# Counting a graph's edges with narrower one-hot products spread over two stages

## The chip, the cores and the metric

The kernel runs on one core of a Trainium2 chip. The metric is the device time of one execution in microseconds (us), as the median of several runs. The engines are TensorE (PE; its weight loads are shown apart as PEld), VectorE (DVE), ScalarE (ACT), GpSimd (POOL) and SyncE (SP, which here only issues transfers). The on-chip memories are SBUF and PSUM, the latter in eight banks of 512 float32 numbers a partition. Line numbers (L924) are those of the kernel before.

## What is computed

The input is a matrix x of 1250 nodes by 1024 features and a list of 20000 edges, each from a source node to a destination node. The result is x plus a two-layer graph network, plus a linear attention, and then a mixture of experts on top. Cut to what matters here:

```python
xn = layernorm(x)
deg_inv = 1 / maximum(segment_sum(ones, dst, 1250), 1)
def sage(h, W_self, W_neigh, b):
    mean = segment_sum(h[src], dst, 1250) * deg_inv[:, None]
    return h @ W_self + mean @ W_neigh + b
gnn = sage(relu(sage(xn, ...)), ...)
# mix: q and two (k, v) pairs from xn, silu(.) + 0.5, each head normalised; the product of the two
# states k^T v; q @ state; layernorm; @ Wo
x = x + gnn + mix
# ffn: layernorm, router, top 2 of 8 experts (1024 -> 512 -> 1024, gelu), + input, layernorm
x = x + ffn(layernorm(x))
```

The kernel never gathers h[src]. It builds the matrix adj[source, destination] of edge counts once, in float16, and writes the segment sum as a product with it.

## The kernel before, in words

Nodes are in T = 10 tiles of 128 (the last has 98), features in KC = 8 chunks of 128. Every weight and activation is split into a float16 high part and a residual, so a float32-like product is three float16 products (L729 to L731). All engines run their own written-out program and meet at semaphores. The stages, in PE's order: four k/v phases of ten tiles each (two k/v pairs by two halves of 512 features; 40 tiles `kv(g)`), ten tiles of q with the attention output behind them (`q_loop`), ten tiles of Wo, ten z chunks (xn @ W_neigh of the first layer, in `z_body`, L928), eight self chunks (xn @ W_self, transposed, `s_chunk`, L960), eight aggregation chunks (`a_chunk`, z times adj), the second layer, the router and the experts, and the final layernorm. The next stage's weights are loaded by SP and converted to float16 by ACT (high part) and DVE (residual, L1412, two conversions after every second tile of a stage); SP's queue order is a fixed list of batches (L404 to L410).

**From edge list to table.** The edges are sorted by source block (source // 128) into ten buckets, each padded to a multiple of 512 rows, in a DRAM table of 50 groups x 4 tiles x 128 rows. DVE works out each edge's row in the second k/v phase, between its own tile work: membership of each of the ten blocks, a running count along the 160 edges of a partition (a scan for each block, L1508), totals over the partitions by two small PE products (`edge_totals`), offsets, positions (ten products, L1537), their sum over blocks, and the row. `blocks_of_groups` then works out each group's block number, on all partitions, in the third phase. POOL scatters the edges to the table by indirect transfers, one for each of the 160 columns (`place`, L508), seven behind the square root of each tile (`kv`, L499 to L501) from the seventh tile of the second phase on; POOL's root is what DVE's normalising of k waits for, then ACT's high part and DVE's residual `k_lo` (L1685), and PE's state products (L783) come last. In the q loop POOL does a root (L541) and a layernorm root a tile, loads the table to SBUF (`edges`) in the second tile, and in Wo loads x tiles and stores result tiles.

**Counting.** For a group of 512 edges of one source block, DVE writes for each of its four tiles of 128 edges two one-hot matrices by comparing an iota with the edge's two numbers: `src_1h`, 128 wide (L1780), and `dst_1h`, 1250 wide (L1782). PE multiplies them (`group`, L917 to L926), 3 products of 512, 512 and 226 columns a tile, into three PSUM banks. ACT copies the three banks to the one SBUF buffer `counts` (L1275), and DVE reads the group's block number into a register (`value_load`) and adds `counts` to that block's row of adj (L1793). The z stage holds all of it: a z chunk is cut in four parts, and five groups stand behind and between them. z takes banks 6 and 7, so one z chunk waits for the evacuation of the one before (`z_hi` on ACT, `z_lo` on DVE); groups alternate between banks 0 to 2 and 3 to 5.

```python
def add_group(g):
    dve.wait_ge(S["grp_copied"], g + 1)
    if not (isinstance(g, int) and g == 0):
        dve.wait_ge(S["grp_added"], g)
    blk = dve.value_load(block_i[0:1, ds(g, 1)], min_val=0, max_val=T - 1)
    row = adj[:, ds(blk, 1), 0:N].rearrange("p a n -> p (a n)")
    dve.tensor_tensor(row, counts[:], row, ALU.add).then_inc(S["grp_added"], 1)
```

**Self stage.** After the first self chunk PE sums adj over the sources with a matrix of ones (the degree, L978); DVE takes the maximum with one (L1817) and the reciprocal (L1819), and PE turns the row into a column with ten small products (L987) behind the second chunk. ACT evacuates each chunk (L1289), POOL stores it to DRAM and fetches it back for the aggregation, where DVE multiplies by the reciprocal degree. Before the z stage PE waits until all ten Wo tiles are evacuated, and DVE until the table and the cleared adj are there and the last Wo tile is stored.

## Time and profile before

| what | value |
|---|---|
| median of 3 runs (lowest, highest) | 1983.78 us (1983.45, 1984.54) |
| the profiled execution | 1982.28 us |
| its span, first to last instruction | 1980.7 us |
| PE busy | 1805.0 us (91%) |
| PE weight loads busy | 989.6 us (50%) |
| DVE busy | 1090.8 us (55%) |
| ACT busy | 619.4 us (31%) |
| POOL busy | 492.1 us (25%) |
| mean granted TensorE clock | 0.962 of full speed |

The span is what the profile covers; the execution's own time is 1.6 us longer. Busy times of engines overlap, and register, semaphore and transfer-issuing instructions are not counted in them. Matmuls are pipelined: one is shown longer than the time from its start to the next one's, so steps are read from start to start. The stretches named later are cut where PE's work changes: the z stage begins at 722.67, the self stage at 944.90.

### The profile page before, as it was taken

The numbers are of one execution on the slowest core, as the hardware profiler recorded it, in microseconds if no ns is written. First come the engines' busy times: TensorE is split into PE (matmuls) and PEld (weight loads), VectorE is DVE, ScalarE is ACT, GpSimd is POOL, SyncE is SP. The second block draws the span as 40 slices with busy tenths as digits, with TensorE's granted clock in tenths as the row PEclk, the third lists the DMA queues.
The fourth block names the chain that finished last, engine by engine and source line by source line (L and its number), as shares of the span: only waits on it lengthen the run. The fifth ranks groups of instructions, "written<-read, shape, count | busy, mean of one in ns | idle before, by whom it ended". The sixth has DMA issues, their size and how long they took to land. (4 is left out here: it accounts for less than half of the span.)

```text
span 1980.7 us, 30040 instructions
## 1 busy us (share of the span) xinstructions
PE 1805.0 (91%) x10458; PEld 989.6 (50%) x10458; DVE 1090.8 (55%) x1754; ACT 619.4 (31%) x802; POOL 492.1 (25%) x515
## 2 busy tenths in 40 slices
PE   7999999999999999999999999999949999999900
PEld 3454444444555444444555544444426677766600
DVE  6756655555774448888302422233455767677455
ACT  4432223232454003333111112001015556565311
POOL 2221578785221300000000000021221111111066
PEclk9999999999999999999999999999978999999955
DMA  5210202011110530100122111132257888888654
GB/s 219 88 43 22 75 23 63 23 44 47 43 42 1 191 106 3 40 21 21 48 94 100 52 54 42 54 113 89 85 199 277 304 302 291 307 304 305 234 170 148
DMA packets 68673, 232.17 MB, mean 117 GB/s; under 512 B 12448, under 2 KB 12704, under 8 KB 68608
## 3 DMA queue, kind: packets, MB, share of 16 engines
q1 hardware_dynamic: 39600, 141.80, 20.2%
q0 software_dynamic: 29008, 89.48, 13.1%
q8 instruction: 43, 0.70, 0.1%
q14 instruction: 22, 0.18, 0.0%
HBM read 186.96 MB, written 44.29 MB: 117 GB/s over the span
## 5 line engine op out<-in xcount | busy, mean ns | idle before, releaser
L729 PE MATMUL ps<-wslot,act_hi 128*128 128x512 f16 x1280 | 486.0, 380 | 3.9 <-issue 2.4
L730 PE MATMUL ps<-wslot,act_hi 128*128 128x512 f16 x1280 | 485.6, 379 | 0.0
L731 PE MATMUL ps<-wslot,act_lo 128*128 128x512 f16 x1280 | 485.6, 379 | 0.0
L731 PEld LDWEIGHTS ps<-wslot,act_lo 128*128 (+1 forms) x1280 | 125.3, 98 | 151.7 <-issue 1.1
L729 PEld LDWEIGHTS ps<-wslot,act_hi 128*128 (+1 forms) x1280 | 125.4, 98 | 148.7 <-issue 5.5
L730 PEld LDWEIGHTS ps<-wslot,act_hi 128*128 (+1 forms) x1280 | 125.3, 98 | 139.7 <-issue 0.6
L1991 DVE SCALAR_TENSOR_TENSOR wslot<-stage,wslot 128x1024 f16<-128x1024 f32 x128 | 152.9, 1223 | 52.7 <-ACT wslot L1368 52.0
L508 POOL DMA_INDIRECT bucket_rows<-pay,idx x160 | 160.1, 1000 | 47.0 <-issue 45.9
L1108 PE MATMUL ps<-xT_hi,wslot 128*128 128x256 f16 x544 | 149.0, 274 | 0.0
L1109 PE MATMUL ps<-xT_lo,wslot 128*128 128x256 f16 x544 | 148.9, 274 | 0.0
L1110 PE MATMUL ps<-xT_hi,wslot 128*128 128x256 f16 x544 | 148.9, 274 | 0.0
L1412 DVE SCALAR_TENSOR_TENSOR wslot<-stage,wslot 128x1024 f32 (+1 forms) x80 | 104.1, 1343 | 79.3 <-ACT wslot L1148 79.0
L1368 ACT ACTIVATE wslot<-stage 128x1024 f16<-128x1024 f32 x128 | 129.6, 1045 | 42.2 <-DMA stage<-in_weights 42.2
L924 PE MATMUL ps<-dst_1h,src_1h 128*128 128x512 f16 (+1 forms) x600 | 113.4, 340 | 8.6 <-DVE dst_1h L1782 8.6
L1275 ACT ACTIVATE counts<-ps 128x1250 f16<-128x1250 f32 x50 | 60.7, 1213 | 157.5 <-PE ps L924 85.3
L1782 DVE TENSOR_SCALAR dst_1h<-iota_d,edges 128x1250 f16<-128x1250 f16 x200 | 108.7, 544 | 0.5 <-issue 0.5
L501 POOL TENSOR_TENSOR nrm<-ssq,half_pow 128x8 f32<-128x8 f32 x40 | 75.9, 1897 | 111.9 <-DVE ssq L1663 111.4
L1122 PE MATMUL ps<-wslot,gelu_hi 128*128 128x512 f16 x272 | 103.1, 379 | 0.0
L1123 PE MATMUL ps<-wslot,gelu_hi 128*128 128x512 f16 x272 | 103.1, 379 | 0.0
L1124 PE MATMUL ps<-wslot,gelu_lo 128*128 128x512 f16 x272 | 103.1, 379 | 0.0
L1148 ACT ACTIVATE wslot<-stage 128x1024 f32 (+1 forms) x80 | 80.0, 1044 | 53.9 <-DMA stage<-in_weights 29.2
L676 POOL DMA_DIRECT2D moe_rows<-yo x34 | 19.0, 560 | 310.4 <-DVE yo L2002 307.6
(299 smaller groups left out, 2883.8 us busy)
## 6 DMA issues: line engine op xcount, KB each, us to landing
stage<-in_weights SPq DMA_DIRECT2D x208, 512.0 KB, 4.9
moe_rows<-yo POOLq DMA_DIRECT2D x34, 512.0 KB
b_bc<-in_b SPq DMA_DIRECT2D x17, 512.0 KB, 6.1
xin<-in_x SPq DMA_DIRECT2D x10, 512.0 KB, 5.8
xin<-in_x POOLq DMA_DIRECT2D x10, 512.0 KB, 6.2
mixed<-mo POOLq DMA_DIRECT2D x10, 512.0 KB, 3.4
xm<-mixed POOLq DMA_DIRECT2D x10, 512.0 KB, 4.3
y<-yb POOLq DMA_DIRECT2D x10, 512.0 KB, 4.1
```

Of the source, the lines that this page charges most:

```text
L508: pool.indirect_dma_start(out=bucket_rows, out_offset=bass.IndirectOffsetOnAxis(ap=idx[:, n:n + 1].bitcast(U32), axis=0), in_=pay[:, n, :] ...
L729: pe.matmul(ps[:, b, :], lh, w_at(s, pos, 0, 0, 512), start=(pos == 0), stop=False)
L730: pe.matmul(ps[:, b, :], lh, w_at(s, pos, 1, 0, 512), start=False, stop=False)
L731: m = pe.matmul(ps[:, b, :], ll, w_at(s, pos, 0, 0, 512), start=False, stop=(pos == KC - 1))
L924: m = pe.matmul(ps[:, 3 * par + n, 0:w_], src_1h[:, par, t, :], dst_1h[:, par, t, c0:c0 + w_], start=(t == 0), stop=(t == TG - 1))
L1108: pe.matmul(o, w_at(slot, k, 0, f * P, P), rh, start=(k == 0), stop=False)
L1109: pe.matmul(o, w_at(slot, k, 0, f * P, P), rl, start=False, stop=False)
L1110: m = pe.matmul(o, w_at(slot, k, 1, f * P, P), rh, start=False, stop=(k == KC - 1))
L1368: act.activation(wslot[:, 8 * (1 - par) + 4 * j + f, 0, :], t, ACT.Copy, scale=SW)\
L1412: dve.scalar_tensor_tensor(at(1), stage[:, j, :], SW, at(0), ALU.mult, ALU.subtract)\
L1782: m = dve.tensor_scalar(dst_1h[:, par, t, :], iota_d[:], edges[:, ds(col, 1), 1], None, ALU.is_equal)
L1991: dve.scalar_tensor_tensor(at(1), t, SW, at(0), ALU.mult, ALU.subtract)\
```

## The change

Buckets are now (source block, 256 destinations): 10 x 5 = 50, each padded to a multiple of 256 rows. A group is two tiles of 128 edges (TG = 2, GP = 256) and its product 128 x 256; two groups make a pair with one PSUM bank. There are room and loop turns for 128 groups, whatever the edges are. Three pairs go into each z chunk (30 pairs) and the other 34 are spread over the eight self chunks (`self_pairs`); z chunks alternate between banks 4, 5 and 0, 1, pairs use banks 6 and 7. ACT copies a pair, 512 wide, to one of two `counts` buffers, and DVE adds its halves in two narrow adds, each to its own place in adj. DVE's one-hots run two pairs ahead, with four buffers.

Since there are 50 memberships, scans and positions, the sorting on DVE takes the second and the third k/v phase, with membership and running counts in bytes; the bucket number of each group now comes from one comparison and a small PE product (`bucket_row`), as one row on one partition. Only 157 scatters are left (no padding columns): eight behind each root of the fourth phase, three behind each q tile, six behind each of seven Wo tiles but fewer in the last, with the table's load two Wo tiles before the end. The degree product moves behind the self chunks, its column products behind the second aggregation chunk. PE and ACT no longer wait for all Wo evacuations before the first z chunk, but before the second. The third phase's loops (PE, DVE, ACT) and the q and Wo loops of POOL are written out. On SP one more weight batch goes ahead of the bias rows. The weight conversions of the self stage are spread over its chunks.

The core of the diff (declarations, and the old forms of functions shown above, are left out):

```diff
-TG = 4
-GROUPS = 50
+TG = 2
+GP = TG * P
+CH = 256
+CHUNKS = NP // CH
+BUCKETS = T * CHUNKS
+PAIRS = ((E + BUCKETS * (GP - 1)) // GP + 1) // 2
+GROUPS = 2 * PAIRS
 SPP = GROUPS * TG
+Z_PAIRS = 3
...
-SCATTERS = 7
-assert SCATTERS * (3 * T - 6) >= EJ
+PLACED = -(-E // P)
+KV_PLACED = 8 * T
+Q_PLACED = 3 * (T + 3)
+WO_PLACED = 6
+assert KV_PLACED + Q_PLACED + WO_PLACED * (T - 3) >= PLACED > KV_PLACED + Q_PLACED
...
 COLS = [(0, 512), (512, 512), (1024, N - 1024)]
-assert GROUPS >= E // (TG * P) + T and GROUPS == 5 * T
+assert GROUPS <= P and Z_PAIRS * T < PAIRS
...
+def self_pairs(o):
+    return Z_PAIRS * T + (PAIRS - Z_PAIRS * T) * o // KC
...
 batch_load(2)
+batch_load(3)
 sp.wait_ge(S["edge_placed"], 2)
...
-for batch in range(3, DENSE + 1):
+for batch in range(4, DENSE + 1):
     batch_load(batch)
...
-for g in range(T, 4 * T):
+for g in range(T, 3 * T):
     kv(g)
...
+pool.wait_ge(S["edge_placed"], 2)
+pool.wait_ge(S["minus_out"], 16)
+for g in range(3 * T, 4 * T):
+    kv(g)
+    for k in range(KV_PLACED // T):
+        place(KV_PLACED // T * (g - 3 * T) + k)
...
-q_loop(pool, q_body)
+    for k in range(Q_PLACED // (T + 3)):
+        place(KV_PLACED + Q_PLACED // (T + 3) * c + k)
+for c in range(T + 3):
+    q_body(c, c % 2, None)
...
+def wo_place(c):
+    n = KV_PLACED + Q_PLACED + WO_PLACED * c
+    for k in range(n, min(n + WO_PLACED, PLACED)):
+        place(k)
...
+for c in range(T):
+    wo_body(c, c % 2, None)
+    if c < T - 2:
+        wo_load(c + 2, c % 2)
+    if c < T - 3:
+        wo_place(c)
+    if c == T - 3:
+        table_load()
...
+def bucket_row():
+    pe.wait_ge(S["edge_tot"], 3)
+    pe.matmul(ps[0:1, 6, 0:P], col[:, 2:3], ident[:], start=True, stop=True).then_inc(S["edge_tot"], 1)
...
-            if ph == 1 and c == 2:
+            if ph == 2 and c == 0:
                 edge_totals()
+            if ph == 2 and c == 3:
+                bucket_row()
...
+pe.wait_ge(S["lnT_f"], T)
+def group(pair, par, h):
+    pe.wait_ge(S["onehot"], 2 * pair + h + 1)
+    if h == 0 and not (isinstance(pair, int) and pair < 2):
+        pe.wait_ge(S["grp_copied"], pair - 1)
+    for t in range(TG):
+        m = pe.matmul(ps[:, 6 + par, h * CH:(h + 1) * CH], src_1h[:, 2 * par + h, t, :],
+                      dst_1h[:, 2 * par + h, t, :], start=(t == 0), stop=(t == TG - 1))
+    m.then_inc(S["grp_ready"], 1)
+def z_body(c, j, conv):
+    if isinstance(c, int) and c == 1:
+        pe.wait_ge(S["wo_biased"], T - 1)
+    if not (isinstance(c, int) and c < 2):
+        pe.wait_ge(S["z_lo"], c - 1)
+    b = 4 - 4 * j
+    q = 0
+    for pos in range(KC):
+        m = nodes_unit([b, b + 1], tile_of(act_hi, c), tile_of(act_lo, c), [0, 1], PLAIN, [pos])
+        if pos == KC - 1:
+            m.then_inc(S["zp_ready"], 1)
+        if pos not in (2, 6):
+            group(Z_PAIRS * c + q // 2, (j + q // 2) % 2, q % 2)
+            q += 1
+chunk_loop(pe, z_body)
+pe.wait_ge(S["w_lo"], 8 * 8)
 pe.wait_ge(S["wo_biased"], T)
...
+def s_chunk(o):
+    if o < 2:
+        pe.wait_ge(S["z_lo"], T - 1 + o)
+    else:
         pe.wait_ge(S["s_biased"], o - 1)
...
+    bank = 3 - 3 * (o % 2)
+    first, last = 2 * self_pairs(o), 2 * self_pairs(o + 1)
+    g = first
+    for k in range(KC):
+        w0, w1 = (wslot[:, 4 * (2 + o // 4) + k // 2, part,
+                        (k % 2) * 512 + (o % 4) * P:(k % 2) * 512 + (o % 4 + 1) * P] for part in (0, 1))
+        for n_pass, (lhs, rhs) in enumerate(((w0, act_hi), (w0, act_lo), (w1, act_hi))):
+            for n, (c0, w_) in enumerate(COLS):
+                m = pe.matmul(ps[:, bank + n, 0:w_], lhs, rhs[:, k, c0:c0 + w_],
+                              start=(k == 0 and n_pass == 0), stop=(k == KC - 1 and n_pass == 2))
+            if k == KC - 1 and n_pass == 2:
+                m.then_inc(S["s_ready"], 1)
+            if 3 * KC * (g - first + 1) <= (3 * k + n_pass + 1) * (last - first):
+                group(g // 2, g // 2 % 2, g % 2)
+                g += 1
+    assert g == last
+for o in range(KC):
+    s_chunk(o)
+pe.wait_ge(S["s_biased"], KC - 1)
+pe.wait_ge(S["grp_added"], GROUPS)
+for n, w_ in enumerate((512, 512, NP - 1024)):
+    for s in range(T):
...
+m.then_inc(S["deg_ready"], 1)
...
 a_chunk(0, 0, True)
+pe.wait_ge(S["dinv_made"], 1)
 a_chunk(1, 1, True)
+pe.wait_ge(S["dinv_made"], 2)
+for t in range(T):
+    m = pe.matmul(ps[:, 7, t:t + 1], dinv[0:1, t * P:(t + 1) * P], ident[0:1, 0:1],
+                  start=True, stop=True)
+m.then_inc(S["dcol_ready"], 1)
 with pe.Fori(1, KC // 2) as i:
...
+def copy_pair(pair, par):
+    act.wait_ge(S["grp_ready"], 2 * pair + 2)
+    if not (isinstance(pair, int) and pair < 2):
+        act.wait_ge(S["grp_added"], 2 * pair - 2)
+    act.activation(counts[:, par].rearrange("p a n -> p (a n)"), ps[:, 6 + par, :], ACT.Copy)                    .then_inc(S["grp_copied"], 1)
 def z_body(c, j, conv):
...
+    copy_pair(Z_PAIRS * c, j)
+    if conv is not None and j == 0:
+        convert(7, conv, False)
+    copy_pair(Z_PAIRS * c + 1, 1 - j)
+    act.wait_ge(S["zp_ready"], c + 1)
...
+    copy_pair(Z_PAIRS * c + 2, j)
...
+for o in range(KC):
+    for pair in range(self_pairs(o), self_pairs(o + 1) - 1):
+        copy_pair(pair, pair % 2)
     act.wait_ge(S["s_ready"], o + 1)
...
+    copy_pair(self_pairs(o + 1) - 1, (self_pairs(o + 1) - 1) % 2)
+    if o % 2 == 0:
+        convert(8, o // 2, False)
...
+src_f, dst_f, s_f, d_f, blk_f, tmp = (es[:, n, :] for n in range(6))
...
-def edge_members():
-    for b in range(T):
+    then(dve.scalar_tensor_tensor(blk_f, s_f, float(CHUNKS), d_f, ALU.mult, ALU.add))
...
+def edge_ranks(r):
+    lo, hi = 4 * r, min(4 * r + 4, BUCKETS)
+    for b in range(lo, hi):
         m = dve.tensor_scalar(member[:, b, :], blk_f, float(b), None, ALU.is_equal)
     then(m)
-def edge_ranks(blocks):
+    for b in range(lo, hi):
         m = dve.tensor_tensor_scan(cum[:, b, :], tmp, member[:, b, :], 0.0, ALU.mult, ALU.add)
     then(m)
-def edge_counts():
...
+def edge_positions(r):
+    out = pos_sum if r == 0 else posb
+    for n in range(CHUNKS):
+        b = CHUNKS * r + n
+        m = dve.scalar_tensor_tensor(out[:, n, :], cum[:, b, :], offs[:, b:b + 1], member[:, b, :],
                                      ALU.add, ALU.mult)
     then(m)
+    if r > 0:
+        then(dve.tensor_tensor(pos_sum[:], pos_sum[:], posb[:], ALU.add))
...
+    then(dve.tensor_reduce(src_f, pos_sum[:].rearrange("p b j -> p j b"), AX.X, ALU.add))
...
+    dve.wait_ge(S["edge_tot"], 4)
+    dve.tensor_copy(block_i[:], ps[0:1, 6, 0:P]).then_inc(S["edge_placed"], 1)
...
+def edge_work(ph, c, early):
+    odd = c % 2 == 1
+    if ph == 1 and c == 0 and early:
         edge_blocks()
+    if ph == 1 and c == 0 and not early:
+        edge_pays()
+    if ph == 1 and c > 0 and (odd or not early) and not (c == T - 1 and not early):
+        edge_ranks(3 * (c // 2) + (0 if odd and early else 1 if odd else -1))
...
-    for b in range(T):
-        m = dve.scalar_tensor_tensor(posb[:, b, :], cum[:, b, :], offs[:, b:b + 1], member[:, b, :],
+def group_buckets():
+    then(dve.tensor_scalar(size[:, 0:BUCKETS - 1], ends[:, 0:BUCKETS - 1], col[:, 1:2], None, ALU.is_le))
+    dve.tensor_reduce(col[:, 2:3], size[:, 0:BUCKETS - 1], AX.X, ALU.add).then_inc(S["edge_tot"], 1)
...
-            edge_work(c, True)
-        if isinstance(c, int) and c == 0 and ph == 3:
+        if ph in (1, 2):
+            edge_work(ph, c, True)
+        if isinstance(c, int) and c == 1 and ph == 3:
             dve.wait_ge(S["bsum_in"], 48)
...
+dve.wait_ge(S["wo_x"], T)
+def one_hots(pair, par):
+    for h in range(2):
+        if not (isinstance(pair, int) and pair < 2):
+            dve.wait_ge(S["grp_ready"], 2 * pair + h - 3)
+        for t in range(TG):
+            at = ds(2 * TG * pair + TG * h + t, 1)
+            dve.tensor_scalar(src_1h[:, 2 * par + h, t, :], iota_d[:, 0:P], edges[:, at, 0], None,
+                              ALU.is_equal)
+            m = dve.tensor_scalar(dst_1h[:, 2 * par + h, t, :], iota_d[:], edges[:, at, 1], None,
+                                  ALU.is_equal)
+        m.then_inc(S["onehot"], 1)
+adj_of = adj[:].rearrange("p t (d n) -> p (t d) n", n=CH)
+def add_pair(pair, par):
+    dve.wait_ge(S["grp_copied"], pair + 1)
+    for h in range(2):
+        if not (isinstance(pair, int) and pair == 0 and h == 0):
+            dve.wait_ge(S["grp_added"], 2 * pair + h)
+        b = dve.value_load(block_i[0:1, ds(2 * pair + h, 1)], min_val=0, max_val=BUCKETS - 1)
+        row = adj_of[:, ds(b, 1), :].rearrange("p a n -> p (a n)")
+        dve.tensor_tensor(row, counts[:, par, h, :], row, ALU.add).then_inc(S["grp_added"], 1)
+def z_low(c, j):
...
+    dve.scalar_tensor_tensor(at(z_lo), banks(4 - 4 * j, 2), 1.0 / SW, at(z_hi), ALU.mult, ALU.subtract)\
...
+    if isinstance(c, int) and c == 1:
+        for k in range(2):
+            dve.wait_ge(S[f"res_out{k}"], 16 * T // 2)
+    for q in range(Z_PAIRS):
+        pair = Z_PAIRS * c + q
+        one_hots(pair, (j + q) % 2)
+        if q == 1 and not (isinstance(c, int) and c == 0):
+            z_low(c - 1, 1 - j)
+        if isinstance(pair, int) and pair == 2:
+            dve.wait_ge(S["zeros_made"], 4)
+        if not (isinstance(pair, int) and pair < 2):
+            add_pair(pair - 2, (j + q) % 2)
...
+for o in range(KC):
+    for pair in range(self_pairs(o), self_pairs(o + 1)):
+        one_hots(pair, pair % 2)
+        if pair == Z_PAIRS * T + 1:
+            z_low(T - 1, 1)
+        add_pair(pair - 2, pair % 2)
+        if o % 2 == 1 and pair == self_pairs(o) + 1:
+            convert(8, o // 2)
+for pair in range(PAIRS - 2, PAIRS):
+    add_pair(pair, pair % 2)
...
```

## Rows read from the trace of the kernel before

**Rows 1.** Busy time by stretch: length, busy us (x instructions), PEclk, DMA share, GB/s.

```profile
262.00:471.00 209.00, 209.00 (x1139) 101.69 (x1137) 110.80 (x201) 62.64 (x92) 166.84 (x153) 1.00 0.12 36
...
722.67:944.90 222.23, 211.80 (x1080) 104.89 (x1081) 184.17 (x468) 76.71 (x67) 0.54 (x1) 1.00 0.06 22
944.90:1054.00 109.10, 107.50 (x615) 60.13 (x616) 18.52 (x11) 16.00 (x14) 3.72 (x7) 1.00 0.19 71
```

**Rows 2.** Timeline of PE: start us, us, line, operation, out<-in; z and expert stage.

```profile
930.52 2.30 PE L924 MATMUL ps<-dst_1h,src_1h 128*128 128x512 f16 x12
932.66 0.38 PE L729 MATMUL ps<-wslot,act_hi 128*128 128x512 f16 x1
...
1608.26 0.27 PE L1108 MATMUL ps<-xT_hi,wslot 128*128 128x256 f16 x1
...
1610.44 0.27 PE L1110 MATMUL ps<-xT_hi,wslot 128*128 128x256 f16 x1
```

**Rows 3.** Waits, 944 to 1060: engine, tile, line <- releaser: us, times, longest.

```profile
PE ps L952 <- DVE dinv L1817: 1.6, 1, 1.6
PE ps L952 <- ACT s L1289: 1.6, 1, 1.6
```

**Rows 4.** Timeline, DVE and ACT, z stage; bracketed: idle before, its releaser.

```profile
723.96 1.22 DVE L1758 TENSOR_TENSOR mo<-mo,xin 128x1024 f32<-128x1024 f32 x1
...
739.20 0.81 DVE L1793 TENSOR_TENSOR adj<-counts,adj 128x1250 f16 x1
739.91 0.25 DVE L1780 TENSOR_SCALAR src_1h<-iota_d,edges 128x128 f16<-128x128 f16 x1
740.08 0.55 DVE L1782 TENSOR_SCALAR dst_1h<-iota_d,edges 128x1250 f16<-128x1250 f16 x1
740.53 0.25 DVE L1780 TENSOR_SCALAR src_1h<-iota_d,edges 128x128 f16<-128x128 f16 x1
...
943.56 1.21 ACT L1275 ACTIVATE counts<-ps 128x1250 f16<-128x1250 f32 x1 [2.20 <-DVE adj L1793]
...
945.54 0.81 DVE L1793 TENSOR_TENSOR adj<-counts,adj 128x1250 f16 x1 [2.08 <-ACT counts L1275]
```

**Rows 5.** Groups of instructions, DVE: xcount | busy us, mean ns | idle before.

```profile
L1819 DVE RECIPROCAL dinv<-dinv 128x1280 f32<-128x1280 f32 x1 | 8.2, 8153 | 0.0
...
L1508 DVE TENSOR_TENSOR_SCAN cum<-es,member 128x160 f16<-128x160 f32 x10 | 4.0, 466 | 0.0
```

**Rows 6.** Timeline, POOL: two roots in the third phase, the last, the first of q.

```profile
300.31 1.67 POOL L501 TENSOR_TENSOR nrm<-ssq,half_pow 128x8 f32<-128x8 f32 x1
...
310.80 1.67 POOL L501 TENSOR_TENSOR nrm<-ssq,half_pow 128x8 f32<-128x8 f32 x1
...
474.81 2.04 POOL L501 TENSOR_TENSOR nrm<-ssq,half_pow 128x8 f32<-128x8 f32 x1 [1.44 <-DVE ssq L1663]
...
487.41 2.90 POOL L541 TENSOR_TENSOR nrm<-ssq,half_pow 128x16 f32<-128x16 f32 x1 [10.56 <-DVE ssq L1706]
```

**Rows 7.** Timeline, PE and DVE: end of the fourth k/v phase, start of q.

```profile
460.66 0.22 PE L783 MATMUL ps<-v_hi,k_hi 128*128 128x128 f16 x1
...
467.69 0.69 DVE L1685 SCALAR_TENSOR_TENSOR k_lo<-kb,k_hi 128x512 f16<-128x512 f32 x1 [0.70 <-ACT k_hi L1215]
...
471.69 0.22 PE L783 MATMUL ps<-v_hi,k_hi 128*128 128x128 f16 x1
...
490.84 1.23 DVE L1725 SCALAR_TENSOR_TENSOR qn<-qs,nrm 128x1024 f32<-128x1024 f32 x1
...
493.75 1.04 PE L739 MATMUL ps<-ident,qn 128*128 128x128 f32 x8
```

**Rows 8.** Busy time by stretch in the q stage (columns as rows 1).

```profile
620.00:630.00 10.00, 7.62 (x55) 5.73 (x54) 3.42 (x7) 3.85 (x9) 0.56 (x1) 0.83 0.01 2
```

**Rows 9.** Timeline, DVE: a tile of the second k/v phase.

```profile
188.52 3.04 DVE L1537 SCALAR_TENSOR_TENSOR posb<-cum,e_small,member 128x160 f32<-128x160 f16 x10
...
195.50 0.69 DVE L1634 SCALAR_TENSOR_TENSOR kb<-ps,bk_bc 128x512 f32<-128x512 f32 x1 [1.38 <-PE ps L731]
```

More of the change, by code:

```diff
@@ L928, in z_body @@
             def z_body(c, j, conv):
-                if not (isinstance(c, int) and c == 0):
-                    pe.wait_ge(S["z_lo"], c)
-                whole = isinstance(c, int) and c == 0
-                for q in range(5):
-                    if q == 0 or (q < 4 and not whole):
-                        m = nodes_unit([6, 7], tile_of(act_hi, c), tile_of(act_lo, c), [0, 1], PLAIN,
-                                       range(KC) if whole else range(2 * q, 2 * q + 2))
-                    if q == (0 if whole else 3):
+                if isinstance(c, int) and c == 1:
+                    pe.wait_ge(S["wo_biased"], T - 1)
@@ L1485, in _ @@
             ln0_lo(3)
-            src_f, dst_f, blk_f, rowf, tmp, loc = (es[:, n, :] for n in range(6))
-            before, size, ends, offs = (e_small[:, n, 0:T] for n in (1, 2, 3, 4))
+            src_f, dst_f, s_f, d_f, blk_f, tmp = (es[:, n, :] for n in range(6))
+            before, size, ends, offs = (e_small[:, n, 0:BUCKETS] for n in (1, 2, 3, 4))
             def edge_blocks():
@@ new lines, in edge_pays @@
+            def edge_pays():
+                dve.scalar_tensor_tensor(pay[:, :, 0], s_f, -float(P), src_f, ALU.mult, ALU.add)
+                dve.scalar_tensor_tensor(pay[:, :, 1], d_f, -float(CH), dst_f, ALU.mult, ALU.add)
+                dve.wait_ge(S["const_made"], 10)
+                dve.tensor_copy(iota_d[:], iota_i[:])
+                then(dve.tensor_copy(col[:, 1:2], col[:, 0:1].bitcast(I32)))
+            def edge_ranks(r):
+                lo, hi = 4 * r, min(4 * r + 4, BUCKETS)
+                for b in range(lo, hi):
@@ L1529, in edge_offsets @@
-                then(dve.tensor_copy(size, ei_small[:, 0:T]))
-                then(dve.tensor_tensor_scan(ends, tmp[:, 0:T], size, 0.0, ALU.mult, ALU.add))
+                then(dve.tensor_copy(before, ps[:, 7, 0:BUCKETS]))
+                then(dve.tensor_scalar(size, ps[:, 7, 64:64 + BUCKETS], float(GP - 1), None, ALU.add))
+                then(dve.tensor_copy(ei, size))
+                then(dve.tensor_scalar(ei, ei, 8, 8, ALU.arith_shift_right, ALU.logical_shift_left))
+                then(dve.tensor_copy(size, ei))
@@ L1591, in edge_work @@
                     edge_places()
-                if c == 5 and early:
+                if ph == 2 and c == 9 and early:
                     edge_rows()
-                if c == 5 and not early:
+                if ph == 2 and c == 9 and not early:
                     edge_spare_rows()
@@ L1601, in router_lo @@
                     .then_inc(S["prep_step"], 1)
-            def blocks_of_groups():
-                then(dve.memset(block_f[:], 0.0))
-                for b in range(T - 1):
-                    then(dve.scalar_tensor_tensor(block_f[:], giota[:], ends[:, b:b + 1], block_f[:], ALU.is_ge, ALU.add))
-                then(dve.tensor_copy(block_i[:], block_f[:]))
             def take_state(ph):
@@ L1786, in add_group @@
-            def add_group(g):
-                dve.wait_ge(S["grp_copied"], g + 1)
-                if not (isinstance(g, int) and g == 0):
-                    dve.wait_ge(S["grp_added"], g)
-                blk = dve.value_load(block_i[0:1, ds(g, 1)], min_val=0, max_val=T - 1)
-                row = adj[:, ds(blk, 1), 0:N].rearrange("p a n -> p (a n)")
-                dve.tensor_tensor(row, counts[:], row, ALU.add).then_inc(S["grp_added"], 1)
-            def z_low(c):
+            dve.wait_ge(S["wo_x"], T)
```

273 lines of the change are left out of this document (75 added, 198 removed).

## The prediction

> **What bounds the kernel now.** I read the busy table first: TensorE (PE) 1805.0 of the 1980.7 us span, VectorE (DVE) 1090.8, GpSimd (POOL) 492.1. PE is the engine to follow, so I asked the view of busy time by stretch where PE is not busy, or is busy with something that need not be there. In the later k/v phases PE works 209.00 of 209.00 us at full clock; in the stretch that forms z and counts the edges it is busy 211.80 of 222.23 us, and in the self stage 107.50 of 109.10 us [rows 1]. So PE sets the end nearly everywhere before the expert part ends, and any PE column taken out is worth its time. The timeline of PE then shows how much of the z stretch is counting: a group of twelve one-hot products starts at 930.52 and the next z product at 932.66, so 2.14 us a group [rows 2], and there are 50. The view of waits names the rest of the stretch's loss and two waits in the self stage, 1.6 us each [rows 3].
>
> **The counting products.** Before, a tile of 128 edges streams 1250 columns, and 200 tiles make 50 x 2.14 = 107.0 us. After, a tile streams 256 columns; 128 groups of two tiles are 256 products. Twenty 256-column products of the expert stage, each with its own weights, take 1610.44 - 1608.26 = 2.18 us, 0.109 us each [rows 2]. So 256 x 0.109 = 27.9 us: **-79.1 us**, all on the path, since the products stand in PE's own order.
>
> **Idle in the z stretch.** PE's 10.4 idle us there [rows 1] have three causes: the wait for the last Wo evacuation, the single z bank pair, and DVE's one-hots (0.62 us a tile) running beside adds and copies that share one counts buffer. The change gives z two bank pairs, counts four half buffers and DVE a shorter tile, so I let all of it go. A new wait comes at the start: PE enters without waiting for the last Wo tile, does an eighth of a z chunk (6 x 0.216 us) to 724.0, then needs the first group. DVE is in its last Wo add from 723.96 to 725.2 [rows 4], and two tiles of one-hots take to 725.9. So 2.0 us come back: **-8.4 us**.
>
> **Self stage.** The wait for the degree's maximum (1.6) and that for the last self evacuation (1.6) go [rows 3], because the degree products now stand behind the self chunks and the aggregation behind them. In their place PE waits once, at the end, for the last pair: ScalarE (ACT) evacuates the last self chunk (1.2, a 1250-wide copy in rows 4), then copies the pair (512 wide, about 0.6), then DVE adds twice. An add that waits starts 945.54 - 944.77 = 0.77 us after the copy that frees it [rows 4], far more than a plain wait, because the block number is read into a register in between. 1.2 + 0.6 + 0.77 + 0.8 = 3.4: **+0.2 us**. The degree's maximum and its 8.2 us reciprocal [rows 5] lie beside the first aggregation chunk, 20 passes of 1250 columns at 2.14/4 us, 10.7 us; were the chunk shorter, the first h chunk would wait. The column products of the degree move and cost the same.
>
> **Does DVE keep up?** From one instruction's start to the next, a 128-wide one-hot takes 0.17 us and a 1250-wide one 0.45 [rows 4], so a 256-wide one takes 0.17 + 128 x 0.28/1122 = 0.20 and a tile 0.37. A pair has four tiles (1.48), an add in the stream (between 0.17 and the 0.71 of a 1250-wide one; I take 0.25, nearest to the short row) and a second add that waits for the first and reads its register (0.77 + 0.25). That is 2.7 us; 64 pairs are 173, ten z residuals and 16 weight residuals of 1024 columns, at the 1.22 of the Wo add [rows 4], are 31: 204 us of the some 235 us that the two stretches will last. ACT's share shrinks, 64 copies of 512 columns for 50 of 1250. So I cost the feed at nothing; PE's products are its cover, and the margin is 31 us. The VectorE page warns against this change: "VectorE: DVE Perf Modes" of the Trainium skill (section on the TRN2 errata) puts a fixed cost on each instruction that reads SBUF and advises tiles of 512 elements or more. With its some 150 fixed cycles a tile would be an estimated 0.41 us and DVE's sum some 215 us, still under 235. The starts in this trace show less (0.17 us for the short one), as such instructions overlap; the rule lifts the chance of the second rival a little.
>
> **Scatters moved on POOL.** Before, seven a tile ride in the k/v phases. Two square-root instructions of POOL with seven scatters between them start 10.49 us apart, so a scatter takes (10.49 - 1.67)/7 = 1.26 us [rows 6], and a tile of PE lasts 471.69 - 460.66 = 11.03 us [rows 7]. The change puts eight into each tile of the fourth phase: 11.8 us, 0.8 us more than PE's tile. POOL falls behind by that each tile. What PE waits for is the key residual: it ends at 468.4 and PE reaches its products at 471.69, 3.3 us of slack [rows 7]. Nine tiles make 7.1, so PE loses **+3.8 us**. Behind the last of these roots stand eight scatters and the q loop's first three, 14 us; the root starts at 474.81, 3.3 late is 478.1, POOL is free at 493.7, and the first q root, which starts at 487.41 now, is 6.3 us late [rows 6]. The normalised q ends at 492.1 and PE wants it at 493.75 [rows 7]: 1.7 us of slack, **+4.7 us**. Later q tiles have 4 us of three scatters in gaps of 6 to 7 us: nothing. In Wo six scatters and two transfers are 8.7 us, under PE's 10.4 us a tile; stores and residual loads behind them come later, but PE asks for an evacuation two tiles on. The last scatter is out, and the table asked for, two tiles before z starts, with some 10 us to land. At 1.17 us a scatter POOL would just keep pace and both terms nearly vanish; with the root at 2.04 us instead of 1.67 (both in rows 6) they are some 3.7 more. Those are the ends.
>
> **Clock.** After a PE wait of 2.4 us near 626 the granted clock of a 10 us stretch is 0.83, so 1.7 us are lost at the 1.2 GHz level [rows 8]; the shorter waits of the z stretch cost no clock [rows 1]. Two of the new waits (q, end of self) are longer than that one: **+3.4 us**, between 0 and 5.
>
> **Sorting on DVE.** 50 buckets instead of ten mean 50 scans of 0.40 us (4.0 us busy for ten [rows 5]) in phase 2 and 50 position products of 0.30 in phase 3, with sums. Per odd tile that is 4.4 to 5.2 us, where no weights are converted. In the tile before 195.50 DVE did 4.7 us of such work (3.04 of it the ten position products) and still waited 1.38 us for PE [rows 9]: nothing, at worst 2 us if byte operands run slower. The block-number chain of the third phase shrinks to two instructions, and three scatters of padding go. The written-out loops, the earlier weight batch and the later bias rows on SP lie beside PE too: the bias rows follow the sort by a tile and are wanted a tile and a half later.
>
> **Sum.** -79.1 - 8.4 + 0.2 + 3.8 + 4.7 + 3.4 = -75.4 us. The profiled execution took 1982.28 us, 1.6 around its span, and is 1.5 under the median of 1983.78; I take the difference from the median: 1908 us.
>
> **Rivals.** *POOL is hidden.* If the lag never reaches PE and the clock holds, the time is 1983.8 - 87.3 = 1896.5. For it: POOL's roots now lag and PE shows no wait in k/v. Against: eight do not fit into 11.03 us. *DVE becomes the bound.* If both adds of a pair pay the 0.77 us, a pair costs 3.6 us and DVE 261 us against 235: +26, 1934. For it: the number read sits before every add. Against: in the stream the add at 739.20 starts with no gap. *Slower.* The same place, dearer: the narrow adds' register reads stall DVE's whole queue. From 4.4 us a pair DVE needs 312 us and the whole gain is spent; at 4.5 it needs 319, 84 more than PE leaves it, and the time is 1992. No row has an add as dear as that takes, 1.8 us more a pair than I assume. That the column count does not fall is no case: the loops fix it, whatever the edges are.
>
> **How the numbers follow.** Forecast 0.50 (1901 to 1916), POOL hidden 0.15, DVE bound 0.20 (1916 to 1940), more POOL or clock loss 0.10 (to 1925), slower 0.04, no change 0.01. No change is within 0.2%, about what a measurement of this kernel can tell. 1894 to 1930 leaves out half of the DVE case and the slower one. All cases but 0.05 are faster.
>
> **What would show it.** Right: PE's group of two near 0.22 us, z stretch near 119 us, one wait near 3 us before the degree products, a wait near 5 us in the second q tile, key roots on POOL 11.8 us apart in the fourth phase. Wrong: repeated PE waits for one-hots in z or self (DVE bound), roots on time (POOL hidden), or PE waits in phases 2 and 3 (sorting not hidden).

## The result, and the profile after

The changed kernel takes 1921.43 us (median of 4 runs, 1919.62 to 1923.15) against 1984.16 for the kernel before: a ratio of 0.9684, 95% interval 0.9667 to 0.9701. The forecast was 1908, range 1894 to 1930. The gain is 62.7 us where 75.4 were forecast. The profiled execution has a span of 1918.1 us, 62.6 less than before:

```profile
## 1 busy us (share of the span) xinstructions
PE 1734.7 (90%) x10116; PEld 957.1 (50%) x10116; DVE 1096.9 (57%) x2063; ACT 595.2 (31%) x816; POOL 500.0 (26%) x512
```

Cut at the two marks of the kernel before (first z product, 722.67 there; first aggregation product, 1057.69 there), which stand at 738.60 and 990.25 now, the 62.6 are three numbers: **15.9 us lost before z**, **83.4 won from z to the aggregation** (335.0 to 251.7), **4.8 lost after it**. Some work has also crossed the second mark: the ten column products of the degree, 2.3 us, stood ahead of it before and stand behind it now. PE's timeline before, and now:

```profile
977.53 2.39 PE L987 MATMUL ps<-ident,dinv 1*128 1x1 f32 x20
979.85 0.70 PE L952 MATMUL ps<-act_hi,wslot 128*128 128x512 f16 x3
```

```profile
1011.48 2.39 PE L1041 MATMUL ps<-ident,dinv 1*128 1x1 f32 x20
```

So by these marks the forecast had +10.2, -87.9 and +2.3 (one of its two clock losses falls in the first, one in the second), and of the 4.8 lost at the end 2.3 are only these products at their new place. Busy time by stretch of the changed kernel (columns as in [rows 1]; the first three stretches run from the end of the first k/v phase through the second and third and most of the fourth):

```profile
83.00:262.00 179.00, 179.00 (x996) 89.23 (x995) 127.18 (x283) 59.50 (x89) 34.12 (x23) 1.00 0.12 42
262.00:360.00 98.00, 98.00 (x528) 47.18 (x526) 76.46 (x158) 29.39 (x43) 18.12 (x9) 1.00 0.10 33
360.00:471.00 111.00, 107.08 (x582) 51.31 (x581) 55.76 (x105) 30.05 (x45) 78.05 (x72) 1.00 0.17 53
500.00:510.00 10.00, 6.53 (x28) 3.05 (x26) 4.64 (x7) 4.62 (x5) 7.06 (x5) 0.83 0.01 0
685.00:695.00 10.00, 9.90 (x39) 4.14 (x40) 3.78 (x4) 0.00 (x0) 7.88 (x9) 0.83 0.33 105
...
850.00:960.00 110.00, 110.00 (x662) 64.22 (x660) 73.80 (x335) 33.34 (x46) 3.19 (x6) 1.00 0.21 74
960.00:990.25 30.25, 25.33 (x144) 13.99 (x142) 12.45 (x51) 8.06 (x11) 2.14 (x4) 0.94 0.32 120
740.00:750.00 10.00, 5.55 (x21) 2.47 (x21) 6.66 (x27) 0.60 (x1) 0.54 (x1) 0.83 0.62 231
1010.00:1020.00 10.00, 10.00 (x55) 6.01 (x54) 4.38 (x3) 1.25 (x1) 0.54 (x1) 0.83 0.15 49
```

The sorting costs PE nothing (179.00 of 179.00 and 98.00 of 98.00 busy); PE loses its first 3.9 us in the fourth phase. Five stretches show a mean clock below 1: four at 0.83 over 10 us and one at 0.94 over 30, some 1.7 us each, that the kernel before does not have there. What PE waited for, the view of its waits tells (380 to 990; engine, tile, line <- releaser: us in all, times, longest):

```profile
PE ps L885 <- DVE qT_lo L1730: 5.9, 6, 2.4
PE ps L814 <- DVE k_lo L1705: 4.9, 7, 1.0
PE ps L1021 <- DVE adj L1815: 4.9, 1, 4.9
PE ps L955 <- DVE dst_1h L1801: 4.5, 1, 4.5
PE ps L765 <- DVE qn L1745: 3.5, 1, 3.5
PE ps L755 <- DVE mo L1773: 3.3, 2, 2.1
PE ps L755 <- DVE wslot L1442: 1.8, 1, 1.8
...
```

Two of them were there before (the view of the kernel before, 380 to 1060):

```profile
PE ps L852 <- DVE qT_lo L1710: 6.2, 8, 2.4
...
PE ps L729 <- DVE mo L1753: 1.2, 1, 1.2
```

The waits behind the first are, in this order: the key residual in the fourth phase, the last adds ahead of the degree products, the first one-hots of z, the first normalised q, two evacuations of Wo (one before), and a weight residual at the start of q. Behind most of them stands POOL. Its timeline shows two roots of the fourth phase, 12.20 us apart with eight scatters between (others are 11.76 apart), and, at the end of Wo, the store of tile 7 and the table's load:

```profile
436.51 1.67 POOL L517 TENSOR_TENSOR nrm<-ssq,half_pow 128x8 f32<-128x8 f32 x1
...
448.71 1.67 POOL L517 TENSOR_TENSOR nrm<-ssq,half_pow 128x8 f32<-128x8 f32 x1
...
733.32 0.58 POOL L575 DMA_DIRECT2D mixed<-mo  x1
...
738.62 0.55 POOL L591 DMA_DIRECT2D edges<-bucket_rows  x1 [4.15 <-DMA bucket_rows<-pay,idx]
```

and the timeline of DVE shows what hangs on it: the last key tile of the phase, which waits for its root, with its residual (L1705) and a weight residual (L1442) right behind it, an evacuation of Wo that waits for a store queued behind scatters, the last add of Wo, and the first one-hot waiting for the table:

```profile
474.38 0.17 DVE L1696 TENSOR_SCALAR nrm<-nrm 128x8 f32<-128x8 f32 x1 [6.34 <-POOL nrm L517]
...
476.22 0.69 DVE L1705 SCALAR_TENSOR_TENSOR k_lo<-kb,k_hi 128x512 f16<-128x512 f32 x1 [0.69 <-ACT k_hi L1253]
477.31 2.36 DVE L1442 SCALAR_TENSOR_TENSOR wslot<-stage,wslot 128x1024 f32 x2 [0.41 <-ACT wslot L1186]
...
683.72 1.23 DVE L1773 SCALAR_TENSOR_TENSOR mo<-ps,bsum 128x1024 f32<-128x1024 f32 x1 [6.84 <-DMA mixed<-mo]
...
741.10 1.23 DVE L1778 TENSOR_TENSOR mo<-mo,xin 128x1024 f32<-128x1024 f32 x1 [0.27 <-DMA xin<-in_x]
743.64 0.25 DVE L1799 TENSOR_SCALAR src_1h<-iota_d,edges 128x128 f16<-128x128 f16 x1 [1.32 <-DMA edges<-bucket_rows]
```

The counting products are as forecast: two of 256 columns stand at 750.48 and the next z product at 750.69, 0.21 us a group.

### The profile page after: what moved, and what is told of

Read it like the earlier page. It is cut to its first block and busy times, and to the rows that moved or that the text cites. A ratio compares the mean times of both kernels' runs of the same rounds, so it can differ in the third digit from the quotient of the medians.

```text
span 1918.1 us, 29575 instructions
## 1 busy us (share of the span) xinstructions
PE 1734.7 (90%) x10116; PEld 957.1 (50%) x10116; DVE 1096.9 (57%) x2063; ACT 595.2 (31%) x816; POOL 500.0 (26%) x512
## 5 line engine op out<-in xcount | busy, mean ns | idle before, releaser
L757 PEld LDWEIGHTS ps<-wslot,act_lo 128*128 128x128 f16 (+1 forms) x1280 | 125.7, 98 | 152.4 <-issue 2.5
L755 PEld LDWEIGHTS ps<-wslot,act_hi 128*128 128x128 f16 (+1 forms) x1280 | 125.7, 98 | 143.8 <-issue 5.1
L756 PEld LDWEIGHTS ps<-wslot,act_hi 128*128 128x128 f16 (+1 forms) x1280 | 125.7, 98 | 138.6 <-issue 1.9
L524 POOL DMA_INDIRECT bucket_rows<-pay,idx x157 | 166.6, 1061 | 49.6 <-issue 45.0
L1442 DVE SCALAR_TENSOR_TENSOR wslot<-stage,wslot 128x1024 f32 (+1 forms) x80 | 104.1, 1342 | 7.2 <-ACT wslot L1186 6.7
L1005 PE MATMUL ps<-act_hi,wslot 128*128 128x512 f16 (+1 forms) x384 | 87.2, 339 | 0.0
L1253 ACT ACTIVATE k_hi<-kb 128x512 f16<-128x512 f32 x40 | 25.2, 630 | 199.8 <-DVE kb L1700 199.8
L1815 DVE TENSOR_TENSOR adj<-counts,adj 128x256 f16 x128 | 37.1, 290 | 74.4 <-DVE adj L1815 49.6
```

The costliest lines, as they stand in the source:

```text
L524: pool.indirect_dma_start(out=bucket_rows, out_offset=bass.IndirectOffsetOnAxis(ap=idx[:, n:n + 1].bitcast(U32), axis=0), in_=pay[:, n, :] ...
L755: pe.matmul(ps[:, b, :], lh, w_at(s, pos, 0, 0, 512), start=(pos == 0), stop=False)
L756: pe.matmul(ps[:, b, :], lh, w_at(s, pos, 1, 0, 512), start=False, stop=False)
L757: m = pe.matmul(ps[:, b, :], ll, w_at(s, pos, 0, 0, 512), start=False, stop=(pos == KC - 1))
L1442: dve.scalar_tensor_tensor(at(1), stage[:, j, :], SW, at(0), ALU.mult, ALU.subtract)\
```

## The experiments

Theory: the counting is won as forecast, and what is missing was lost to POOL's queue (a scatter takes its time from whichever root or store stands behind it) and to the last adds. Rivals: DVE's narrow work as the limit, and register reads as its price. All times are medians with the ratio to the kernel before.

**1. Fewer scatters in the fourth phase and in Wo, more in q.**

```diff
-KV_PLACED = 8 * T
-Q_PLACED = 3 * (T + 3)
-WO_PLACED = 6
+KV_PLACED = 6 * T
+Q_PLACED = 6 * (T + 3)
+WO_PLACED = 3
```

> The 157 scatters spread as 6 a tile in the fourth k/v phase, 6 a q tile and 3 a Wo tile, for 8, 3 and 6. Theory: the loss before the z stage is POOL's queue alone, in each of the three stages. Six scatters and a root are 6 x 1.265 + 1.67 = 9.3 us, under PE's tile of 11.03, so the seven waits for the key residual (4.9 us in all), the wait for a weight residual at the end of the phase (1.85) and that of the first q tile (3.5, and 1.8 of clock behind it) go; three scatters and two transfers are 5 us in Wo, so the wait of 2.1 us there and 1.8 of clock go, and the table is asked for earlier, so that the wait at the start of z falls from 4.5 to about 2. Sum -18.4: about 1903 us. Rival 1, only the fourth phase matters and Wo's and z's waits have another cause: about 1909. Rival 2, POOL's scatters in q now delay q instead: no better than 1915.

1920.76 us, 0.9681 (0.9665 to 0.9697): nothing won. PE's waits, 380 to 990:

```profile
PE ps L885 <- DVE qT_lo L1730: 11.5, 7, 2.4
...
PE ps L755 <- DVE mo L1773: 3.0, 1, 3.0
PE ps L765 <- DVE qn L1745: 3.0, 1, 3.0
...
PE ps L955 <- DVE dst_1h L1801: 2.2, 1, 2.2
```

The key residual and the weight residual are gone and the wait for one-hots is 2.2, as the theory has it; but six scatters at one place of a q tile make q wait instead (11.5 for 5.9), and the first q root still stands behind twelve scatters. Wo's wait, which was to go, stays at 3.0: the scatters behind the last q root hold up the clearing of adj on POOL (from 663.65; from 657.39 in the changed kernel), and the first store of Wo stands behind that. Rival 2 holds: the loss moved.

**2. As in the changed kernel, but little in Wo.**

```diff
-Q_PLACED = 3 * (T + 3)
-WO_PLACED = 6
+Q_PLACED = 5 * (T + 3)
+WO_PLACED = 2
```

> Eight scatters a tile in the fourth phase as in the changed kernel, but 5 a q tile and 2 a Wo tile for 3 and 6. Theory: the waits in Wo and at the start of z come from the scatters that stand in Wo ahead of the stores, so 2.1 + 1.8 + 2.5 = 6.4 us go, while all waits of the fourth phase and of the first q tile stay: about 1915 us. Rival, the lag is made in the fourth phase and only carried on: within 1 us of the changed kernel, 1921.

1919.20 us, 0.9672 (0.9656 to 0.9688); the interval contains the changed kernel's ratio, so the sum doesn't decide. The waits do: Wo waits 1.2 once instead of 3.3, one-hots 2.2 instead of 4.5, the fourth phase the same 5.0, and the q stage gives part of it back (6.8 and 4.4 for 5.9 and 3.5). With as many scatters in the fourth phase, Wo's and z's waits go with the scatters in Wo.

**3. Scatters where POOL waits anyway.**

```diff
+Q_EARLY = [0] + [3] * T + [0, 0]
+Q_LATE = [0] + [4] * T + [5, 6]
+Q_PLACED = sum(Q_EARLY) + sum(Q_LATE)
-KV_PLACED = 8 * T
-WO_PLACED = 6
+KV_PLACED = 7 * T
+WO_PLACED = 1
...
+                n = KV_PLACED + sum(Q_EARLY[:c]) + sum(Q_LATE[:c])
+                for k in range(Q_EARLY[c]):
+                    place(n + k)
                 if at(2, T + 2):
                     pool.wait_ge(S["o_var"], c - 1)
...
+                for k in range(Q_LATE[c]):
+                    place(n + Q_EARLY[c] + k)
```

> The scatters put where POOL waits anyway: 7 a tile in the fourth phase (10.5 us with the root, under PE's tile of 11.03), none behind q tile 0, then in each q tile 3 between the two roots, where POOL waited 4.3 us in the changed kernel, and 4 behind the second, where it was idle for 2.1 beside three scatters; 11 after the last q root, one a Wo tile. Theory: what PE loses before the z stage is POOL's queue order, so with no root late the waits of the fourth phase (4.9), of the weight residual (1.85), of the first q tile (3.5 and 1.8 of clock) and the second one in Wo (2.1 and 1.8) go, and the wait at the start of z is near 2 instead of 4.5: about 1904 us, and PE enters the z stage near 724 us instead of 738.6. Rival, POOL cannot hold 157 scatters in these stages at all, so that other waits of PE appear in q or in Wo as in the first run: 1915 to 1921.

1904.76 us, 0.9600 (0.9586 to 0.9613), as forecast. Busy time of the end of the k/v phases, and PE's waits, 380 to 990:

```profile
262.00:471.00 209.00, 209.00 (x1142) 101.70 (x1141) 136.00 (x270) 62.22 (x92) 93.44 (x78) 1.00 0.13 44
```

```profile
PE ps L890 <- DVE qT_lo L1735: 9.7, 8, 2.4
PE ps L1026 <- DVE adj L1820: 4.9, 1, 4.9
PE ps L960 <- DVE dst_1h L1806: 2.2, 1, 2.2
PE ps L760 <- DVE mo L1778: 1.7, 1, 1.7
...
```

The waits that the theory put on POOL's order are gone or back at their old or forecast size (Wo 1.7, one-hots 2.2), and the same number of scatters costs some 17 us less. PE enters the z stage at 728.7, not near 724 as expected: q's waits grew to 9.7, against 6.2 in the kernel before.

**4. Five pairs in a z chunk: what a pair costs DVE.**

```diff
-Z_PAIRS = 3
+Z_PAIRS = 5
...
-                    if pos not in (2, 6):
+                    while 2 * Z_PAIRS * (pos + 1) >= KC * (q + 1):
                         group(Z_PAIRS * c + q // 2, (j + q // 2) % 2, q % 2)
```

> Five pairs in a z chunk instead of three, 14 in the self stage instead of 34. PE's work is the same; the z chunk has 12.6 us of it. Theory: a pair costs DVE 2.7 us; five, a z residual and half of two weight residuals are 13.5 + 1.2 + 1.2 = 15.9 us, so DVE sets the z stage, 10 x 3.3 = 33 us are lost there and none in the self stage: about 1954 us, with PE waiting for one-hots in every z chunk. Rival 1, both adds of a pair pay the register read (3.6 us a pair): 20.4 us a chunk, about 2000. Rival 2, DVE's instructions overlap so far that a pair costs under 2 us: within 5 us of the changed kernel.

1970.66 us, 0.9932 (0.9912 to 0.9952); PE waits 38.1 us for one-hots, 37 times. So DVE is the bound there, between the theory and rival 1. DVE's timeline in a chunk, from one pair's first one-hot (802.07) to the next pair's (805.46):

```profile
802.07 0.26 DVE L1800 TENSOR_SCALAR src_1h<-iota_d,edges 128x128 f16<-128x128 f16 x1
...
804.06 0.29 DVE L1816 TENSOR_TENSOR adj<-counts,adj 128x256 f16 x1 [0.47 <-issue]
805.20 0.29 DVE L1816 TENSOR_TENSOR adj<-counts,adj 128x256 f16 x1 [0.85 <-DVE adj L1816]
805.46 0.26 DVE L1800 TENSOR_SCALAR src_1h<-iota_d,edges 128x128 f16<-128x128 f16 x1
```

3.39 us a pair, not 2.7: before the first add of a pair DVE stands idle too (0.47), before the second 0.85.

**5 and 6. The adds without the register read**, at three and at five pairs a z chunk; the placing of the counts is left out in both.

```diff
-                    b = dve.value_load(block_i[0:1, ds(2 * pair + h, 1)], min_val=0, max_val=BUCKETS - 1)
-                    row = adj_of[:, ds(b, 1), :].rearrange("p a n -> p (a n)")
+                    row = adj_of[:, 0:1, :].rearrange("p a n -> p (a n)")
```

> The adds of the counts go to one fixed place of the matrix of counts, without the read of the bucket number into a register; so the placing of the counts is left out. Theory: the read is what makes the second add of a pair start 1.05 us after the first; without it the step falls to about 0.3 us, a pair to 2.0 us of DVE, and PE gains only at the end of the self stage, where it waits 4.9 us for the last adds: three steps of about 0.75 us and some clock, so 1917 to 1919 us. Rival, the step is the wait for the add before it: it stays at 1.05 us and the time at 1921.

> Five pairs in a z chunk, and the adds go to one fixed place without the read of the bucket number, so the placing of the counts is left out. In the run with five pairs a pair took DVE 3.39 us in the loop; with the fixed place and three pairs it took 1.96. Theory: the two register reads, some 0.7 us each, are what makes DVE the bound; without them a chunk is 9.8 + 1.2 + 1.0 = 12.0 us of DVE, under PE's 12.6, so the waits for one-hots are gone and the time is 1917 to 1923 us. Rival, the one-hots alone are too many for a z chunk: still over 1940.

With three pairs 1920.46 us, 0.9673 (0.9657 to 0.9689). The last wait fell from 4.9 to 2.5 as expected, but the first one-hots came later (6.6 for 4.5; the cause stays open), so the total shows nothing. DVE's timeline has a pair in 972.76 to 974.73, 1.97 us, the adds in one run:

```profile
972.76 0.61 DVE L1814 TENSOR_TENSOR adj<-counts,adj 128x256 f16<-128x256 f16 x2
...
974.73 0.61 DVE L1814 TENSOR_TENSOR adj<-counts,adj 128x256 f16<-128x256 f16 x2
```

With five pairs 1920.37 us, 0.9679 (0.9661 to 0.9697), 50 us less than with the reads, and one wait for one-hots is left, at the start. The reads, with the addresses taken from them, are the whole difference: (3.39 - 1.97)/2 = 0.71 us each. The edit takes out both at once, so the read's share alone is not shown.

**7. Both reads of a pair ahead of its waits**, five pairs a z chunk.

```diff
+                at = [dve.value_load(block_i[0:1, ds(2 * pair + h, 1)], min_val=0, max_val=BUCKETS - 1) for h in range(2)]
                 dve.wait_ge(S["grp_copied"], pair + 1)
...
-                    b = dve.value_load(block_i[0:1, ds(2 * pair + h, 1)], min_val=0, max_val=BUCKETS - 1)
-                    row = adj_of[:, ds(b, 1), :].rearrange("p a n -> p (a n)")
+                    row = adj_of[:, ds(at[h], 1), :].rearrange("p a n -> p (a n)")
```

> Five pairs in a z chunk, with both bucket numbers of a pair read ahead of the waits for the copy and for the add before. Theory: what costs is the read itself, which holds DVE's queue until the number is in the register, so that moving it saves only what one read hides behind the other: a pair 2.7 to 3.1 us, a time between 1940 and 1962. Rival, the read is only dear because it stands between two adds that wait for each other: a pair near 2.0 and a time near 1922. Other rival, no change: 1971.

1958.84 us, 0.9873 (0.9855 to 0.9891): 12 us of the 50. The two adds now run together, but DVE still stands idle 1.2 us ahead of them:

```profile
799.00 0.72 DVE L1816 TENSOR_TENSOR adj<-counts,adj 128x256 f16 x2 [1.17 <-issue]
...
802.38 0.72 DVE L1816 TENSOR_TENSOR adj<-counts,adj 128x256 f16 x2 [1.17 <-issue]
```

Such a pair takes 3.38 us, as before, and not the 2.7 to 3.1 expected; the idle time shrinks to some 0.2 only where a z residual stands ahead of the adds, and goes where weight residuals do. Moving the read hides little of it.

**8. The self stage's last pairs earlier** (on top of 3).

```diff
-            return Z_PAIRS * T + (PAIRS - Z_PAIRS * T) * o // KC
+            return Z_PAIRS * T + sum([5, 4, 5, 4, 5, 4, 5, 2][:o])
...
-                        if 3 * KC * (g - first + 1) <= (3 * k + n_pass + 1) * (last - first):
+                        if g < last and 3 * KC * (g - first + 1) <= (2 if o == KC - 1 else 1) * (3 * k + n_pass + 1) * (last - first):
```

> As the run before, and the 34 pairs of the self stage no longer spread evenly: 5, 4, 5, 4, 5, 4, 5 and 2 a chunk, the last two in the first half of the last chunk. Theory: the wait of 4.9 us ahead of the degree products, with some 1.6 us of clock behind it, is the last two pairs' copies and adds; with half a self chunk (6.4 us) of other products behind them it goes: 5 to 6.5 us less than the run before, about 1898 us. Rival, DVE has no room for five pairs a chunk (15 us of PE's work): PE then waits for one-hots in the self stage, and the gain is under 2 us.

1905.67 us, 0.9602 (0.9589 to 0.9615): nothing won, and neither account was right. PE never waits for one-hots in the self stage, and the wait is still 4.4. ScalarE's timeline tells why: the last products ended near 958.7, but the pair's copy comes only behind the evacuation of the last chunk.

```profile
965.08 1.30 ACT L1334 ACTIVATE s<-ps,colv 128x1250 f32<-128x1250 f32 x1 [9.46 <-PE ps L1010]
966.28 0.59 ACT L1311 ACTIVATE counts<-ps 128x512 f16<-128x512 f32 x1
```

**9. That copy ahead of the evacuation.**

```diff
+                behind = 1 if o < KC - 1 else 0
-                for pair in range(self_pairs(o), self_pairs(o + 1) - 1):
+                for pair in range(self_pairs(o), self_pairs(o + 1) - behind):
                     copy_pair(pair, pair % 2)
...
-                copy_pair(self_pairs(o + 1) - 1, (self_pairs(o + 1) - 1) % 2)
+                if behind:
+                    copy_pair(self_pairs(o + 1) - 1, (self_pairs(o + 1) - 1) % 2)
```

> As the run with the emptied last self chunk, and ScalarE copies the last pair ahead of the last self chunk's evacuation instead of behind it. In that run the last products of the pair were done near 958.7, but the copy stood in ScalarE's queue behind the evacuation, which waits for the chunk's end, and began at 966.28. Theory: it is this place in ScalarE's queue, not the place of the products, that keeps PE waiting ahead of the degree products; with the copy first the wait of 4.4 us goes, and some 1.6 us of clock with it: 1899 to 1901 us. Rival, PE then waits for the evacuation of the chunk before or for DVE all the same: within 2 us of the run before, 1904 to 1906.

1898.40 us, 0.9572 (0.9558 to 0.9586), 7 us less than run 8. The profiled execution took 1893.18 us, 5.2 less than the median, so the others may show more than it does. In it PE's waits from 720 to 990 are down to one, that at the start of z:

```profile
PE ps L960 <- DVE dst_1h L1808: 2.2, 1, 2.2
```

**10. The column products behind the last aggregation chunk** (on top of 9).

```diff
             a_chunk(1, 1, True)
-            pe.wait_ge(S["dinv_made"], 2)
-            for t in range(T):
...
             with pe.Fori(1, KC // 2) as i:
                 a_chunk(2 * i, 0, False)
                 a_chunk(2 * i + 1, 1, False)
+            pe.wait_ge(S["dinv_made"], 2)
+            for t in range(T):
...
```

> As the run with the copy first, and the ten small products that turn the reciprocal degree into a column stand behind the last aggregation chunk instead of the second. In the changed kernel the granted clock fell from 1.00 to 0.53 right behind them, at a cost of some 1.8 us; in the kernel before it did not. Theory: the fall belongs to what ran shortly before (a wait for the degree, then the small products), so that far behind the wait it does not come: 1.8 us less than the run with the copy first. Rival 1, the small products alone cause it, wherever they stand: the same time. Rival 2, with the wait ahead of the degree gone the clock holds at either place: the same time, and no fall in the run with the copy first.

1894.88 us, 0.9553 (0.9538 to 0.9568): the interval overlaps that of run 9, so this is inconclusive. The profiled execution of run 9 has no fall of the clock behind the column products, so there was none to move; that of run 11, with the same place and no wait ahead of the degree either, has one (a mean of 0.83 over 10 us). Neither the place nor that wait decides it alone. What does, stays open.

**11. One scatter less a q tile** (on top of 9).

```diff
-Q_LATE = [0] + [4] * T + [5, 6]
-WO_PLACED = 1
+Q_LATE = [0] + [3] * T + [6, 7]
+WO_PLACED = 2
```

> As the run with the copy first, with 3 scatters instead of 4 behind the second root of a q tile, 13 instead of 11 after the last q root and 2 a Wo tile instead of one. With four, PE's waits for the transposed q in the q stage were 9.7 us in all against 6.2 in the kernel before. Theory: one scatter less a q tile gives back those 3.5 us, and two a Wo tile cost nothing, as in the second run: 1896 to 1898 us. Rival, the waits in q come from the three scatters between the roots: the same time as the run with the copy first.

1901.46 us, 0.9584 (0.9571 to 0.9598): not better. q's waits fell only from 9.7 to 8.5, and Wo's rose from 1.7 to 3.0: with thirteen scatters after the last q root instead of eleven, POOL starts to clear adj 1.1 us later, and the first store of Wo stands behind that. Here, and in run 9:

```profile
649.09 10.78 POOL L575 MEMSET adj<- 128x12800 f16 x1
```

```profile
647.95 10.78 POOL L575 MEMSET adj<- 128x12800 f16 x1
```

What the rest of q's waits comes from was not settled.

## Why the prediction was right, and where it was off

The time lies inside the stated range, but not in the band of the forecast's own case (1901 to 1916, chance 0.50): it is where "more POOL or clock loss" was put (to 1925, chance 0.10), and that case is what the runs show. "DVE bound" (1916 to 1940, chance 0.20) covers the number too, but PE waited for one-hots only once, at the start of z.

**Counting products (-79.1): right.** 0.21 us a group; the z stretch lasts 123.0 us (to 861.63), the forecast's 119 but for the longer wait and the clock at its start. **Idle in z (-8.4): right but for its start.** All waits in the stage went; the new one at its start took 4.5 instead of 2.0. The step that failed is "two tiles before z starts, with some 10 us to land". The load stands two tiles early in POOL's queue, but POOL was late itself: it stored tile 7, which DVE had finished at 727.46, at 733.32, behind the last scatters. Then the load waited 4.15 us for those scatters to land and went out at 738.62, as PE entered z. That costs 1.3 of the 2.5 us (DVE's idle time before the first one-hot). The other 1.2 are the last add of Wo, which ended 3.7 us after PE entered z where the forecast had 2.5, as its tile waited 1.08 us for that same late store to free its buffer. With Wo relieved (runs 2 and 3) the wait is 2.2, the forecast's size.

**Self stage (+0.2): the wait foreseen, its end mis-sized and one path left out.** Both waits of [rows 3] went and one at the end came, 4.9 instead of 3.4: evacuation (1.2) and copy (0.6) as in the sum, but from the copy's end at 979.95 to that of the second add at 983.0 it is 3.1 instead of 1.6. DVE was not waiting for that copy alone. Its last six adds stand in a row from 976.72 on, each with its read; the add before the last pair starts only at 979.95, and the pair's own follow:

```profile
979.95 0.29 DVE L1815 TENSOR_TENSOR adj<-counts,adj 128x256 f16 x1 [0.76 <-DVE adj L1815]
981.07 0.29 DVE L1815 TENSOR_TENSOR adj<-counts,adj 128x256 f16 x1 [0.83 <-DVE adj L1815]
982.72 0.29 DVE L1815 TENSOR_TENSOR adj<-counts,adj 128x256 f16 x1 [1.35 <-issue]
```

So two paths, DVE's adds and ScalarE's evacuation and copy, end close together here. Run 5 shortens the adds (2.5), run 8 empties DVE and still waits 4.4 for the copy, and only run 9, which also puts the copy first, ends the wait.

**Scatters in the fourth phase and q (+3.8, +4.7): right, near in size.** 4.9 and 3.5; the roots stand 11.76 or 12.20 us apart, where 11.8 was forecast. **Scatters in Wo ("PE asks for an evacuation two tiles on", nothing): wrong.** It looked at PE and left out DVE, which waits for the store of the tile two before; PE's waits there rose by 2.1. **Missing:** the weight residual behind the late key residual (1.8), which is what stands next on the waiting engine.

**Clock (+3.4): mis-sized.** Five falls of some 1.7 us, not two: q, Wo, start of z, degree, column products. This is the largest part of the miss, 5.2 us. The misses are 5.2 (clock) + 2.5 (start of z) + 2.1 (Wo) + 1.8 (weight residual) + 1.5 (self) + 1.1 (fourth phase) - 1.2 (q) = 13.0, against 12.8 by the spans.

**DVE keeps up: right in outcome, wrong in margin.** The 2.7 us a pair left 31 us. The loop of z pays the read before both adds, as the second rival assumed (3.6): 3.39 us a pair in run 4. By the forecast's own sum that is an estimated 248 us against its 235, so that PE did not wait was in part luck: some adds stand behind a residual and show no idle time ahead of them, and PE's waits at both ends made the two stretches longer (244.6 us from 738.60 to 983.16). DVE's waits in the changed kernel's z stage, 746 to 856, show what was left: it waited 3.8 us in all for PE, and stood idle far longer between the two adds of a pair.

```profile
DVE adj L1815 <- DVE adj L1815: 21.7, 26, 0.9
...
DVE src_1h L1799 <- PE ps L955: 3.8, 7, 0.9
```

One-hots cost what was taken: a tile starts every 0.36 us (0.37 forecast). The page "VectorE: DVE Perf Modes" of the Trainium skill (section on the TRN2 errata), with its fixed cost for each such instruction, came to an estimated 0.41 us a tile; the measured step is shorter. What made DVE scarce was the register read. **Sorting (nothing): right**, as the first two stretches show. **POOL hidden** (1896.5) did not occur; run 3 comes within 8.3 us of it by the order of the scatters alone.

## What to carry to other kernels

Work that is moved to an idle engine is paid by the next instruction behind it in that engine's queue; put it where the engine waits, between two of its own waits, and count for each waiting instruction not only the engine that needs its result but the stores and buffers it frees. When products are cut narrower, price the bookkeeping for each piece, the register read above all, in the loop in which it runs: its cost shows only where the engine is full. At the end of a stage look at the queue order of every engine in the chain, as the last copy behind an evacuation held what moving the products could not free.
